# Attention with queries picked three groups ahead and rings of eight slots; its 110 network units moved into the mean stage

**Trace summary.** One profiled execution on the slowest core, in us unless ns is written; L12 is line 12 of the kernel. 1 busy time (PEld: TensorE's weight loads), 2 busy tenths in 40 slices (PEclk: granted clock), 3 DMA queues, 4 the chain that ended last, 5 costly groups with the idle time before them and its releaser, 6 DMA issues. The chain is left out here.

```text
span 11940.2 us, 197178 instructions
## 1 busy us (share of the span) xinstructions
PE 8303.7 (70%) x51344; PEld 6228.7 (52%) x51345; DVE 6585.4 (55%) x12017; ACT 4669.7 (39%) x8907; POOL 3185.2 (27%) x3246
## 2 busy tenths in 40 slices
PE   3787778776657777777567777777747656666564
PEld 2555555466646666666445555555535545454453
DVE  5777777799942222222544555554565555555556
ACT  2444444433334444444333333333334433333332
POOL 0000000000000000000045555555505555555554
PEclk9898988899989999999777777777778777777776
DMA  2222222354422333233021111111115555554444
GB/s 83 102 106 104 105 103 102 120 175 166 169 72 95 96 96 95 94 95 98 17 59 43 43 42 42 43 43 43 43 35 151 147 145 142 146 146 143 145 143 119
DMA packets 634626, 1180.46 MB, mean 99 GB/s; under 512 B 215640, under 2 KB 295818, under 8 KB 615011
## 3 DMA queue, kind: packets, MB, share of 16 engines
q1 hardware_dynamic: 505288, 861.87, 22.7%
q0 software_dynamic: 129280, 317.93, 9.4%
HBM read 902.78 MB, written 276.57 MB: 99 GB/s over the span
## 5 line engine op out<-in xcount | busy, mean ns | idle before, releaser
L1706 POOL DMA_INDIRECT conv_rows<-y_dram,conv_stage x1616 | 1551.3, 960 | 4783.6 <-issue 4122.2
L1915 POOL DMA_INDIRECT att_kv_rows<-kv_dram,att_stage x1616 | 1626.4, 1006 | 1545.3 <-DVE att_msgs L2045 827.1
L1074 DVE SCALAR_TENSOR_TENSOR mean_rest<-mean_counts,mean_high 128x896 f16<-128x896 f32 x343 | 373.9, 1090 | 1544.8 <-ACT mean_high L1035 1544.7
L751 PE MATMUL conv_part<-conv_msgs,conv_hot 128*128 128x256 f32 x3232 | 1061.3, 486 | 171.9 <-DVE conv_msgs L1769 120.5
L1121 PE MATMUL mean_sum_ps<-wh,mean_turned 128*128 128x129 f32 x4802 | 702.8, 286 | 435.2 <-ACT mean_turned L1043 434.7
L927 ACT ACTIVATE late_hid<-att_mlp,late_b 128x512 f32<-128x512 f32 x440 | 285.1, 685 | 1757.7 <-remote 736.6
L751 PEld LDWEIGHTS conv_part<-conv_msgs,conv_hot 128*128 128x128 f32 x3232 | 764.4, 249 | 335.6 <-DVE conv_msgs L1769 115.7
L1719 PEld LDWEIGHTS conv_w_ps<-conv_w,conv_hid 100*128 100x128 f32 x3240 | 506.1, 238 | 827.0 <-ACT conv_hid L1686 547.0
L916 PE MATMUL att_mlp<-late_w,late_hid 128*128 128x128 f32 x3520 | 590.1, 334 | 477.5 <-ACT late_hid L927 410.8
L1686 ACT ACTIVATE conv_hid<-conv_hid_ps 100x512 f32<-100x512 f32 x406 | 240.7, 593 | 1733.7 <-remote 912.5
L293 PE MATMUL count_ps<-count_cols,count_rows 128*128 128x392 bf16 x3920 | 791.6, 350 | 179.5 <-DVE count_cols L259 174.2
(11 more groups left out here) (276 smaller groups left out, 16408.8 us busy)
## 6 DMA issues: line engine op xcount, KB each, us to landing
c_dram<-count_counts SPq DMA_DIRECT2D x392, 392.0 KB, 2.4
mean_counts<-c_dram SPq DMA_DIRECT2D x343, 448.0 KB, 3.5
att_w_rows<-w_dram SPq DMA_DIRECT2D x404, 256.0 KB
soft_counts<-c_dram SPq DMA_DIRECT2D x98, 1024.0 KB, 4.8
w_dram<-mlp_w SPq DMA_DIRECT2D x294, 256.0 KB, 2.4
mlp_feats<-in_feats SPq DMA_DIRECT2D x295, 192.0 KB, 2.6
soft_counts<-c_dram SPq DMA_DIRECT2D x49, 1088.0 KB, 5.0
att_lanes<-lo_dram SPq DMA_DIRECT2D x404, 128.0 KB
```

The lines of the kernel that those rows point to most:

```text
L751: ins = nc.tensor.matmul(part, c.hot[:, s, t, :], rows[:, t, :], start=half == 0 and t == 0, stop=half == 1 and t == T - 1)
L1074: nc.vector.scalar_tensor_tensor(rest[:, m], counts[:, m], 0.25, high[:, m], ALU.mult, ALU.subtract).then_inc(rest_done, 1)
L1706: pool.indirect_dma_start(rows[:, s, t, :], None, y_dram, bass.IndirectOffsetOnAxis(ap=stage[:, s, t:t + 1], axis=0)).then_inc(gathered[s] ...
L1915: pool.indirect_dma_start(kv_rows[:, s, t, :], None, kv_dram, bass.IndirectOffsetOnAxis(ap=stage[:, s, t:t + 1], axis=0)).then_inc(gathere ...
```

**Starting point.**

| | before |
|---|---|
| median of 3 runs | 11957.12 us (11951.96 to 11960.78) |
| profiled execution | 11942.06 us, span 11940.2 us |
| TensorE busy | 8303.7 us (70%) |
| VectorE busy | 6585.4 us (55%) |
| ScalarE busy | 4669.7 us (39%) |
| GpSimd busy | 3185.2 us (27%) |
| mean stage | about 3400 to 5755 us of the span |
| attention stage | about 8955 to 11885 us of the span |

**Reference program.**

```python
# second layer
nbr_sum = jax.ops.segment_sum(x[row], col, num_segments=num_nodes)
deg = jax.ops.segment_sum(jnp.ones_like(col, dtype=x.dtype), col, num_segments=num_nodes)
aggregated = nbr_sum / jnp.clip(deg, 1.0)[:, None]
...
# fourth layer: D = 128, H = 8, HD = 16, hidden width 256
w_ij = silu(edge_feats @ rad_w0 + rad_b0) @ rad_w1 + rad_b1
w_ij = w_ij + silu(chi_scalar @ sph_w0 + sph_b0) @ sph_w1 + sph_b1
q = (node_feats @ wq).reshape(-1, H, HD)[receivers]
k = (node_feats @ wk).reshape(-1, H, HD)[senders]
alpha = (q * w_ij * k).sum(axis=-1) / jnp.sqrt(jnp.float32(HD)) * cutoffs[:, None]
v = (node_feats @ wv).reshape(-1, H, HD)[senders]
out = jax.ops.segment_sum(alpha[..., None] * v, receivers, num_segments=n_nodes) / 16.0
```

**Change tried.** Three things are done.

- The attention stage has no network units any more; windows 0 to 11 of the mean stage have six units and windows 12 to 48 have five (257 in all instead of 147), at the steps that `MEAN_UNITS` lists: half the first layer at step q, half at q + 1, the whole second layer at q + 2.
- In attention, VectorE prepares the 0/1 matrix four groups ahead and TensorE picks queries three groups ahead (one before). The rings for the receivers' lanes, the messages and ScalarE's matrix have eight slots, those of the 0/1 matrix, the queries' windows and the query products four or five. Loop bodies hold eight groups.
- GpSimd waits in each fourth group for sums that are older than the message it waits for anyway, so that the sums' slots need no wait in the others.

```diff
@@ -30,6 +30,8 @@
 R = 7
 NB = NW // R
 MUL = 32
+V = 2 * S
+NV = NG // V
 HEADS, HD = 8, 16
 HID = 256
 SG = 8
@@ -42,8 +44,8 @@
 UB = 3
 COUNT_PAIR0, COUNT_PAIR1 = {0: 0, 3: 1, 5: 2}, {1: 0, 4: 1, 6: 2}
 COUNT_HALF0, COUNT_HALF1 = {2: 0, 5: 1, 7: 2}, {3: 0, 5: 1, 7: 2}
-MEAN_PAIR0, MEAN_PAIR1 = {0: 0, 4: 1, 8: 2}, {1: 0, 5: 1, 9: 2}
-MEAN_HALF0, MEAN_HALF1 = {3: 0, 7: 1, 11: 2}, {4: 0, 8: 1, 12: 2}
+MEAN_UNITS = {6: (0, 2, 4, 7, 9, 11), 5: (0, 3, 6, 8, 11)}
+MEAN_SIXES = 12
 FP = NT // 16
 LN_EPS = 1e-5
...
-    half, part = s % 2, c.part[s // 2]
+    half, part = s % 2, c.part[s // 2 % 2]
     pe.wait_ge(c.hot_done, g + 1)
...
-                def body(w, last):
-                    u = unit + UB * w
+                def body(w, last, per):
+                    u = mean_unit(w, per, unit)
...
+                        for n, q in enumerate(MEAN_UNITS[per]):
+                            if (q + 1) // 2 == m:
+                                mlp.load_next(sp, u + n)
+                        for n, q in enumerate(MEAN_UNITS[per]):
+                            if (q + 2) // 2 + 1 == m:
+                                mlp.store(sp, u + n)
+                    mlp.store(sp, u + per - 1)
...
+                with sp.Fori(0, MEAN_SIXES) as w:
+                    body(w, False, 6)
+                with sp.Fori(MEAN_SIXES, NW - 1) as w:
+                    body(w, False, 5)
+                body(NW - 1, True, 5)
+                mlp.finished(sp, mean_unit(NW, 5, unit) - 1)
...
+                def units(u, at, per):
+                    for n, q in enumerate(MEAN_UNITS[per]):
+                        if at == q + 2:
+                            mlp.tensor_second(nc, pe, u + n, range(T))
+                        if at == q:
+                            mlp.tensor_first(nc, pe, u + n, range(2))
+                        if at == q + 1:
+                            mlp.tensor_first(nc, pe, u + n, range(2, 4))
+
...
+                with pe.Fori(0, MEAN_SIXES) as w:
+                    body(w, False, 6)
+                with pe.Fori(MEAN_SIXES, NW - 1) as w:
+                    body(w, False, 5)
+                body(NW - 1, True, 5)
...
 
-        c = LaneSums(nc, st, "att", iota, spans, acc, D, banks=2)
-        mlp.psum(nc, st, "att")
-        twos, ones = 14, 96
-        units = 2 * twos + ones - twos
-        assert mlp.start + units == NG
-
-        def unit_of(i, per):
-            return 2 * i if per == 2 else i + twos
+        c = LaneSums(nc, st, "att", iota, spans, acc, D, banks=2, slots=V)
+        ahead = S - 1
         kv_rows = sb("kv_rows", [P, S, T, 2 * D])
...
+        lanes = sb("lanes", [P, V, GE], bf16)
+        hot_t = sb("hot_t", [P, S, GE], bf16)
+        q_both = sb("q_both", [P, S, 3, D], bf16)
...
+        msgs = sb("msgs", [P, V, T, D])
+        q_ps = st.enter_context(nc.psum_tensor("att_q_ps", [P, S + 1, T, D], f32))
...
+                def step(i, s, more_indices, more_lanes):
+                    g = V * i + s
+                    load_w(s % S, g)
+                    if more_indices:
+
+                        sp.wait_ge(gathered[s % S], 16 * T * (rounds(i, s) + 1))
+                        load_indices(s % S, g + S)
+                    if more_lanes:
+
+                        sp.wait_ge(hot_t_done, g + 1)
+                        load_lanes(s, g + V)
...
+                def step(i, s):
+                    g = V * i + s
+                    pool.wait_ge(staged[s % S], 16 * (rounds(i, s) + 1))
+
+                    pool.wait_ge(msg_done, g + 1)
+                    if s % S == S // 2:
+
+                        pool.wait_ge(c.sums_done, V + g - S + 2)
+                    pool.sem_inc(turn, 1)
+                    for t in range(T):
+                        pool.indirect_dma_start(
+                            kv_rows[:, s % S, t, :], None, kv_dram,
+                            bass.IndirectOffsetOnAxis(ap=stage[:, s % S, t:t + 1], axis=0)).then_inc(gathered[s % S], 16)
...
+                def pick_q(s, g, k):
+                    pe.wait_ge(hot_t_done, g + 1)
+                    pe.wait_ge(q_ready, k + 1)
+
+                    pe.wait_ge(msg_done, g + 1)
+                    products(s, s % S, q_both[:, s // 2 % S]).then_inc(q_done, 1)
...
+                def step(i, s, first, last=False):
+                    g, k = V * i + s, S * i + s // 2
+                    if not last or s % S == 0:
+                        pick_q((s + ahead) % V, g + ahead, k + (s % 2 + ahead) // 2)
+                    pick_q_x(s, k)
+                    if s > 0:
+                        sums(s - 1, g - 1, S * i + (s - 1) // 2)
+                    elif not first:
+                        sums(V - 1, g - 1, S * i - 1)
+                    if s % S < 2 and not (first and s < 2):
+
+                        sums_x((s % S * 2 + 1 + s // S * S - S) % V, S * i + s // S * 2 + s % S - 2)
+
...
+                def columns(s, g, count):
+
+                    dve.wait_ge(lanes_in[s], 16 * count)
+
+                    dve.wait_ge(q_done, V + g - S + 1)
+                    nc.vector.tensor_scalar(hot_t[:, s % S], lanes[:, s], own_lane[:], None, ALU.is_equal).then_inc(hot_t_done, 1)
...
+                def step(i, s, own, first, last=False):
+                    g, k = V * i + s, S * i + s // 2
+
+                    dve.wait_ge(c.sums_done, g + 1)
+                    dve.wait_ge(gathered[s % S], 16 * T * (rounds(i, s) + 1))
+                    dve.wait_ge(w_in[s % S], 16 * (rounds(i, s) + 1))
+                    own.mark(nc.vector.tensor_tensor(qk[:], w_rows[:, s % S], kv_rows[:, s % S, :, 0:D], ALU.mult))
+                    q_of_turns(Reach(dve, spans, k), k, s, g)
+                    dve.wait_ge(q_done, V + g + 1)
+                    own.wait()
+                    own.do(nc.vector.tensor_tensor(qk[:], q_ps[:, s % S], qk[:], ALU.mult))
+                    own.do(nc.vector.tensor_reduce(alpha[:], qk[:].rearrange("p t (h d) -> p t h d", h=HEADS), AX.X, ALU.add))
+                    v = kv_rows[:, s % S, :, D:].rearrange("p t (h d) -> p t h d", h=HEADS)
+                    nc.vector.tensor_tensor(msgs[:, s].rearrange("p t (h d) -> p t h d", h=HEADS), v,
+                                            over(alpha[:], [P, T, HEADS, HD], 3), ALU.mult).then_inc(msg_done, 1)
+                    if not last:
+                        if s % 2 == 0:
+                            q_windows((s + S) // 2 % S, k + S // 2)
+                        columns((s + S) % V, g + S, i + 1 + s // S)
+                    if s % S < 2 and not (first and s < 2):
+                        pair = S * i + s // S * 2 + s % S - 2
+                        add((s % S * 2 + 1 + s // S * S - S) % V, 2 * pair + 1, pair)
 
```

More of the change, by code:

```diff
@@ L936, in vector, with mean_unit @@
         nc.vector.tensor_tensor(self.w[:], self.w[:], over(self.cut[:, bass.ds((self.start + u) * T, T)], [P, T, D], 2), ALU.mult).then_inc(self.w_taken, 1)
[L941 to L971, removed]
+def mean_unit(w, per, unit):
+    return unit + (6 * w if per == 6 else MEAN_SIXES + 5 * w)
 def mean_sums(nc, c_dram, x_ext, fours, acc, mlp, unit):
@@ L1043, in copy, with first_layer, body @@
                     nc.scalar.activation(turned[:, h, 0:size], turn_ps[:, h, 0:size], ACT.Copy).then_inc(copy_done, 1)
[L1045 to L1052, removed]
+                def first_layer(u, at, per):
+                    for n, q in enumerate(MEAN_UNITS[per]):
+                        if at == q:
+                            mlp.scalar(nc, act, u + n, range(2))
+                        if at == q + 1:
+                            mlp.scalar(nc, act, u + n, range(2, 4))
+                def body(w, last, per):
+                    u = mean_unit(w, per, unit)
                     for m in range(CH):
@@ L1078, in take, with body @@
                     nc.vector.tensor_copy(win(acc, w), sum_ps[:, 0:D + 1]).then_inc(sum_taken, 1)
-                def body(w, last):
-                    u = unit + UB * w
+                def body(w, last, per):
+                    u = mean_unit(w, per, unit)
                     for m in range(CH):
+                        for n, q in enumerate(MEAN_UNITS[per]):
+                            if (q + 2) // 2 + 1 == m:
+                                mlp.vector(nc, dve, u + n)
                         if m + 2 < CH:
@@ L1094, in _ @@
                 split(0, 1)
-                with dve.Fori(0, NW - 1) as w:
-                    body(w, False)
-                body(NW - 1, True)
+                with dve.Fori(0, MEAN_SIXES) as w:
+                    body(w, False, 6)
+                with dve.Fori(MEAN_SIXES, NW - 1) as w:
+                    body(w, False, 5)
+                body(NW - 1, True, 5)
             @block.tensor
@@ L1138, in body @@
                         sums(w, m, 0)
-                        units(u, 2 * m)
+                        units(u, 2 * m, per)
                         if m + 1 < CH:
@@ L1144, in body @@
                         sums(w, m, 1)
```

(116 more changed lines are left out.)

117 lines of the change are left out of this document (28 added, 89 removed).

**Estimate beforehand.** TensorE's order of work was taken to bound the mean stage, VectorE's work and stalls attention, above GpSimd's load floor. 11957 + 760 - 490 gave 12227 us, set 100 us lower at 12130 us, range 11830 to 12370.

**After the run.** Run time went up by 10.1%.

The changed kernel takes 13153.94 us (median of 8 runs, 13126.89 to 13174.18) against 11948.75 us before in the same session; the ratio is 1.1011, with a 95% interval of 1.0998 to 1.1024. It is 10% slower.

What follows compares the result with a forecast made beforehand.

Steps and rivals of the forecast that it cites:

- what was taken off the sum: Whole kernel: 100 us lower than the summed 12227 us, as stalls may shrink with fewer instructions on each engine.
- forecast +760 us: Mean stage: 110 added units at 8.5 us, less 147 waits of 1.2 us, make it about 760 us longer.
- 8.5 us for each of the 110 added units: Mean stage: some 6.0 us of TensorE stretches per unit, plus waits of about 1.25 us for ScalarE's copy after each first-layer stretch.
- the relief of 176 us: Mean stage: TensorE's wait for VectorE's product, 1.2 us in each of 147 old units, should go.
- forecast -490 us: Attention stage: without units and with queries picked further ahead, 6.1 us a group, 2460 us, giving back about 490 us.
- a fixed toll of 1.5 us a group: Attention: VectorE's own stalls, 2.1 us a group before the query multiplication, only partly removed by looking ahead; some 1.5 us stay.
- GpSimd's floor of 5.2 us a group: Attention: indirect loads of 1.01 us with 0.3 us between; reached if three groups' lead hides every stall, 2100 us, kernel near 11860 us.
- the 25 us forecast for the late network's loads and loop changes: Attention: an extra 25 us counted in before the stage's give-back of about 490 us.

**Why the prediction was wrong.**

The forecast was 12130 us with a range of 11830 to 12370 us, most likely slower; measured were 13154 us. The direction was the likelier one, the size was far off: of the 1024 us, 752 lie in attention, 154 in the mean stage, 18 in attention's start, and 100 are what was taken off the sum because the stalls might shrink further.

**The mean stage, forecast +760 us, measured +914 us.** The forecast was 8.5 us for each of the 110 added units, less 176 us of waits that should go. The mechanism was right, as was the gross price: TensorE was busy for 2505 us instead of 1806 us, 6.36 us a unit, and its waits for ScalarE's copies rose from 435 to 665 us, 2.1 us a unit, 8.45 us together. The mis-sized term was the relief of 176 us (147 waits of 1.2 us for VectorE's product). The kernel before had only 97 such waits, 114 us; the kernel after still had 24 us, and 76 us of new waits took their place, for VectorE's reading of a window's result out of PSUM. The last unit of a window now ends at the window's last step, and in the timeline VectorE's two instructions on it (0.69 us each) stand right in front of that reading. So nearly nothing was given back. This stage is the main cause of the slower kernel: 914 of 1194 us are work, with its waits, put on the engine that already set this stage's time. The wait behind each half of a first layer was no property of the unit: with ScalarE's copies issued ahead of the activations, and nothing else changed, the stage fell from 3267 to 2603 us and the kernel from 13154 to 12486 us.

**The attention stage, forecast -490 us, measured +262 us.** This is the step that failed. It supposed that taking the units away and looking three groups ahead could only help, with VectorE's unexplained gaps as a fixed toll of 1.5 us a group. Two things in the change cost more than that brought:

- GpSimd's wait for sums in each fourth group costs 518 us: without it alone the stage takes 2661 us instead of 3179 us and the kernel 12614 us. The prediction put nothing for that wait. The change was described as waiting for sums older than the message that GpSimd waits for anyway; by the code and the trace they are those of one group later, and such a load starts 14.6 us (median) after its slot is free. The harm lies in where the wait stands: put into every group, it gives 2594 us. In each fourth group it holds GpSimd back and then releases 16 indirect loads at once (34 of 42 bursts in 1200 us), and from the ninth load of a burst on VectorE is busy for 19% of the time against 66% in the first eight. The message that the next wait hangs on is formed only when the burst is over.
- VectorE's loop body of 474 instructions is loaded anew in each pass, six packets of 8 KB. With the code that never runs cut out, the packets fall from 322 to 30 and the stage by 133 us. Doubling the body in the kernel before brings the same packets and makes that kernel 44 us slower.

These two were measured one at a time and need not add up.

**The misreading behind it.** The trace of the kernel before had 478 us of VectorE's idle time in front of the query product in 223 groups, and the prediction took it for VectorE's own stalls, to be carried over at 1.5 us a group. Held against GpSimd's timeline, most of it goes with GpSimd's bursts: 46 gaps of some 6.3 us, about 290 us, begin during the ninth load of a burst of twelve, and over 1200 us of the stage VectorE is busy for only 3% of the time once GpSimd has passed its eighth load without a break. The toll is not fixed but moves with GpSimd's rhythm: the time in such stretches is 165 us of 1200 us in the kernel before and 363 us in the changed one. It does not give the stage's time by itself: without the wait it is still 292 us, and the stage is 518 us shorter. Another 100 us, 40 gaps of 1.5 to 2.9 us, begin almost all during the third load of a burst of four; what they are is open.

**What of the gain was real.** Without the wait attention takes 256 us less than before, and with the wait in every group 323 us less: half and two thirds of the 490 us, for all the rest of the change together. GpSimd's floor of 5.2 us a group (2100 us) was not reached in any run; the best, 2594 us, is 6.4 us a group. Even that gives back only about a third of what the mean stage pays. No run isolates the 25 us forecast for the late network's loads and loop changes; attention's start alone took 18 us more.

**What to carry to other kernels.**

Moving work into another stage is free only if the engine it needs has idle time there that the work can use; here that engine was the one that set the stage, and the waits beside the work came from the order of instructions on a second engine, to be mended before anything was moved in. A rare, coarse wait on an engine that feeds others turns an even stream into bursts: ask whether anything needs the wait (VectorE here waits for the messages' slots itself), count out from the semaphores' starting values which group it stands for, space it evenly if it must stay, and read the feeding engine's timeline beside the idle gaps of the others. When an unrolled body grows, look at the packets on the instruction queue, before and after.

**What the runs showed of the hardware.**

- Long unbroken rows of indirect loads on GpSimd nearly stop the other engines. VectorE's busy share falls from 0.67 to 0.03 before the change and from 0.66 to 0.19 after it once the eighth load is past, ScalarE is busy for 0.04 and 0.07 of the same stretches, and TensorE issues one product in 1.4 us where its operands are ready. VectorE's register instructions, which read no result of another engine, start 1.4 us apart there too. The onset is not fixed: with VectorE's loop body doubled in the kernel before, its share is 0.01 already during the seventh and eighth loads. It is not the fetching of VectorE's loop body: with the code cut so that 30 packets came instead of 322, VectorE was busy for 0.21 of the time from the ninth load on. What the engines lack in these stretches is not known from these runs. With GpSimd's wait in every group and hardly a burst above eight, attention took 2594 us against 3179 us.
- Six packets of 8192 bytes came in each pass over a loop body of 472 or 474 instructions on VectorE, and nearly none over bodies of 239 to 245. The Trainium skill, "Runtime: NRT & Kernel Launch", section "Instruction fetch mechanics", says that most engines hold two blocks of 16 KiB of instructions, 256 each (TensorE more), and that a jump to a place outside them has to fetch the block first. The trace agrees: six packets are three blocks, what a body of 474 instructions covers when it does not begin at a block's edge. They need not coincide with a stall: in the changed kernel none came on that queue between 11494.81 and 11514.86 us, and VectorE stood for 7.05 us in between.
- TensorE's granted clock in attention fell from 0.74 to 0.62, toward the lower of its two levels of 1.2 and 2.4 GHz, as its busy share fell from 0.62 to 0.38, and the fp32 sums took 421 ns in the median instead of 275 ns. That did not bound the stage: with GpSimd's wait in every group it took 2594 us at a clock of 0.61.
